# A graph network layer on one core: last node layer column-tiled, orders on ScalarE and VectorE changed, node halves four groups behind

## The diff under test

1. The last layer is swapped: `wn2_sb` is stationary and the hidden tile moves. The two 512-node parts (`w`) go to partitions 0 to 63 and 64 to 127 of the PSUM tile `ps_msg`, as two column tiles of the array. The tile is shared in time with the edge messages.
2. VectorE adds `bn2` (now a column) and the turned nodes `node_t` in one instruction (`sum_nodes`); TensorE transposes the sum back (`turn_back`), and `bn_stats` and the subtraction read the result in PSUM. The tile `y` and its two additions are gone; `node_t` has two slots.
3. `LAG` is 4 in place of 5, and SyncE's waits and order follow. On VectorE `make_rec` comes before `make_onehots`, and statistics and normalising are one step later; on ScalarE the second ReLU of a half comes last in its step.
4. The first `make_picks`, `make_receivers_low` and `halve_receivers` stand ahead of the branch. TensorE gets `stay_warm` matmuls, whose results nobody reads: 36 at its start and 20 ahead of the turning of the group with 2 * i + s == 3.

```diff
-    LAG = 5
-    KNOWN_GROUPS = LAG - 3
+    LAG = 4
+    KNOWN_GROUPS = LAG - 2
...
-        LAST = (NPAIRS - 1 + LAG) // 2
+        LAST = (NPAIRS + 1 + LAG) // 2
...
+            def stay_warm(bank, n):
+                for k in range(n):
+                    pe.matmul(bank[:, (k % U) * P:(k % U + 1) * P], ident[:, :], ident[:, :], start=True, stop=True)
...
-            def new_nodes(h, w, first):
-                pe.wait_ge(n_relu, 2 * h + w + 1)
-                if w == 0 and not first:
-                    pe.wait_ge(n_added, h)
+            def new_nodes(h):
+                pe.wait_ge(n_relu, 2 * h + 2)
                 for u in range(U):
-                    mm = pe.matmul(ps_new[:, (w * U + u) * D:(w * U + u + 1) * D],
-                                   nhid[:, w, u * P:(u + 1) * P], wn2_sb[:, :], start=True, stop=True)
+                    for w in range(2):
+                        mm = pe.matmul(ps_msg[w * D:(w + 1) * D, u * P:(u + 1) * P], wn2_sb[:, :],
+                                       nhid[:, w, u * P:(u + 1) * P], start=True, stop=True)
                 mm.then_inc(n_new, 1)
+
+            def turn_back(h, first):
+                pe.wait_ge(n_summed, h + 1)
+                if not first:
+                    pe.wait_ge(n_centered, h)
+                for u in range(U):
+                    t = pe.transpose(ps_new[:, u * P:(u + 1) * P], sum_t[:, u * P:(u + 1) * P], ident[:, :])
+                t.then_inc(n_back, 1)
...                 # TensorE, step(i)
                         if has_half(i, s, -1):
-                            new_nodes(h - 1, 1, False)
+                            pe.wait_ge(rec_made, 2 * i + s if edges_too else EG)
+                            new_nodes(h - 1)
...
                         if turned_ahead(i + s, 1 - s):
+                            if 2 * i + s == 3:
+                                stay_warm(ps_new, 20)
                             turn_group(i + s, 1 - s)
                         if edges_too:
+                            if has_half(i, s, -1):
+                                pe.wait_ge(n_summed, h)
                             message_edges(i, s)
+                        if has_half(i, s, -1):
+                            turn_back(h - 1, half_is(i, s, 1))
                         if nodes_too:
                             add_messages(i, s, 1)
-                            new_nodes(h, 0, first)
...                 # ScalarE, step(i)
+                        if has_half(i, s, -2):
+                            root_nodes(h - 2, half_is(i, s, 2))
...
-                        if has_half(i, s, -1):
-                            root_nodes(h - 1, half_is(i, s, 1))
                         if nodes_too:
-                            relu_nodes(2 * h, 0, first)
-                            relu_nodes(2 * h + 1, 1, first)
+                            relu_nodes(h, 0, first)
                         if has_half(i, s, -2):
-                            store_half(h - 2, 1 - s)
+                            store_half(h - 2, s)
                         if edges_too:
                             stage_ahead_fast(i, s)
...
                         if s == 1 and has_edges(i + 1):
                             halve_receivers(i + 1)
+                        if nodes_too:
+                            relu_nodes(h, 1, first)
...                 # VectorE
-                dve.tensor_tensor(y[:, :, :].rearrange("p w (u d) -> p w u d", u=U),
-                                  ps_new[:, :].rearrange("p (w u d) -> p w u d", w=2, u=U),
-                                  xt[:, slot, :, :, :].rearrange("p u w d -> p w u d"), ALU.add).then_inc(n_added, 1)
-                dve.wait_ge(n_added, h + 1)
-                dve.tensor_tensor(by_row, by_row, bn2_b[:, :].unsqueeze(1).to_broadcast([P, 2 * U, D]), ALU.add)\
-                   .then_inc(n_biased, 1)
+                dve.scalar_tensor_tensor(out=sum_t[:, :], in0=ps_msg[:, :], scalar=bn2_c[:, 0:1], in1=node_t[:, slot, :],
+                                         op0=ALU.add, op1=ALU.add).then_inc(n_summed, 1)
...
-                    st = dve.bn_stats(stats[:, u, :], by_row[:, u, :])
+                    st = dve.bn_stats(stats[:, u, :], ps_new[:, u * D:(u + 1) * D])
...                 # VectorE, step(i)
+                        if has_half(i, s, -2):
+                            node_stats(h - 2, half_is(i, s, 2))
                         if has_half(i, s, -1):
-                            add_nodes(h - 1, s, half_is(i, s, 1))
-                        if s == 0 and has_edges(i):
+                            sum_nodes(h - 1, 1 - s, half_is(i, s, 1))
+                        if s == 0 and has_edges(i) and not is_first(i):
                             make_receivers_low(i)
                         if s == 1 and has_edges(i + 1):
                             make_picks(i + 1)
-                        if has_half(i, s, -1):
-                            norm_nodes(h - 1, s, i - 3)
-                        if has_half(i, s, 1):
-                            make_onehots(h + 1, s, i - 2)
+                        if has_half(i, s, -2):
+                            norm_nodes(h - 2, s, i - 3)
                         if has_edges(i):
                             make_rec(i, s)
+                        if has_half(i, s, 1):
+                            make_onehots(h + 1, 1 - s, i - 2 + s)
```

More of the change, by code:

```diff
@@ L138, in gnn_resnorm @@
         bn1_c = sb("bn1_c", [P, 1])
-        bn2_b = sb("bn2_b", [P, D])
+        bn2_c = sb("bn2_c", [P, 1])
         end_ids = sb("end_ids", [P, EG, 2, U], I32)
@@ L184, in gnn_resnorm @@
         aggt = sb("aggt", [P, 4, U * H])
-        node_t = sb("node_t", [P, U * P])
+        node_t = sb("node_t", [P, 2, U * P])
         nhid = sb("nhid", [P, 2, U * P])
-        y = sb("y", [P, 2, U * D])
+        sum_t = sb("sum_t", [P, U * P])
         stats = sb("stats", [P, 2 * U, 6])
@@ L297, in gnn_resnorm @@
         n_new = sem("n_new")
-        n_added = sem("n_added")
-        n_biased = sem("n_biased")
+        n_summed = sem("n_summed")
+        n_back = sem("n_back")
         n_stats = sem("n_stats")
@@ L306, in gnn_resnorm @@
         n_normed = sem("n_normed")
-        NWEIGHTS = 16
+        NWEIGHTS = 17
         block = ctx.enter_context(nc.Block())
@@ L433, in _ @@
                          (be2_c[:, :], be2.rearrange("(d o) -> d o", o=1)),
-                         (bn2_b[:, :], bn2.rearrange("(a d) -> a d", a=1).to_broadcast([P, D]))):
+                         (bn2_c[0:D, :], bn2.rearrange("(d o) -> d o", o=1)),
+                         (bn2_c[D:2 * D, :], bn2.rearrange("(d o) -> d o", o=1))):
                 sp.dma_start(w, a).then_inc(s_weights, 16)
@@ L495, in load_x @@
                     if reused:
-                        sp.wait_ge(n_added, h - 1)
+                        sp.wait_ge(n_turned, h - 1)
                     load_x_of_half(sp, h, slot)
@@ L505, in step @@
                             first = first_edges(h + 1)
[L507 to L511, removed]
+                        if load_next:
+                            load_x(h + 1, 1 - s, not (half_is(i, s, -1) or half_is(i, s, 0)))
+                        if not (isinstance(i, int) and not 0 < i <= EPAIRS):
+                            sp.wait_ge(rec_out[s], 16 * i + 16 * (s == 1 and isinstance(i, int) and i == EPAIRS))
                             sp.sem_inc(sp_passed, 1)
                         if load_next:
-                            load_windows(h + 1, first, s, not (half_is(i, s, -1) or half_is(i, s, 0)))
+                            load_windows(h + 1, first, 1 - s, not (half_is(i, s, -1) or half_is(i, s, 0)))
                         if has_edges(i + 1):
@@ L787, in turn_x, with hide_x @@
                 t.then_inc(n_turned, 1)
-            def hide_x(h, first):
+            def hide_x(h, slot, first):
                 pe.wait_ge(node_copied, h + 1)
@@ L853, in step @@
                         if has_half(i, s, -1):
-                            new_nodes(h - 1, 1, False)
+                            pe.wait_ge(rec_made, 2 * i + s if edges_too else EG)
+                            new_nodes(h - 1)
                         if nodes_too:
-                            pe.wait_ge(x_in[1 - s], 32 * (i - 2 + s))
-                            turn_x(h, 1 - s, first)
+                            pe.wait_ge(x_in[s], 32 * (i - 1))
+                            turn_x(h, s, first)
                         if edges_too and s == 0:
@@ L862, in step @@
                         if nodes_too:
-                            hide_x(h, first)
+                            hide_x(h, s, first)
                             add_messages(i, s, 0)
                         if turned_ahead(i + s, 1 - s):
+                            if 2 * i + s == 3:
+                                stay_warm(ps_new, 20)
                             turn_group(i + s, 1 - s)
                         if edges_too:
+                            if has_half(i, s, -1):
```

(119 more changed lines are left out.)

22 lines of the change are left out of this document (7 added, 15 removed).

## The computation

```python
edge_in = concatenate([edges, x[dst], x[src]], axis=-1)
new_edges = relu(edge_in @ We1 + be1) @ We2 + be2
agg = segment_sum(new_edges, dst, 100000)
node_in = concatenate([agg, x], axis=-1)
new_nodes = relu(node_in @ Wn1 + bn1) @ Wn2 + bn2
out = layernorm(x + new_nodes)          # per node, over 64 features
```

## The kernel as it stood

| | |
|---|---|
| median of 3 runs | 923.45 us (918.51 to 923.74) |
| profiled execution, its time | 924.15 us |
| profiled execution, its span | 922.4 us |
| PE busy | 882.3 us (96%), 7789 instructions |
| PEld busy | 794.3 us (86%) |
| DVE busy | 775.4 us (84%), 2818 instructions |
| ACT busy | 448.4 us (49%) |
| POOL busy | 615.4 us (67%) |
| chain that ended last | PE 92%, DVE 5%, issue 2% |
| DMA | 195.25 MB, mean 212 GB/s |

### One profiled run, no edit

One profiled execution on the slowest core, in us unless ns is written; L12 is line 12 of the kernel. 1 busy time (PEld: TensorE's weight loads), 2 busy tenths in 40 slices (PEclk: granted clock), 3 DMA queues, 4 the chain that ended last, 5 costly groups with the idle time before them and its releaser, 6 DMA issues.

```text
span 922.4 us, 30212 instructions
## 1 busy us (share of the span) xinstructions
PE 882.3 (96%) x7789; PEld 794.3 (86%) x7789; DVE 775.4 (84%) x2818; ACT 448.4 (49%) x888; POOL 615.4 (67%) x604
## 2 busy tenths in 40 slices
PE   2779999999999999999999999999999999999985
PEld 2568998998998998999999899899899899899885
DVE  7326988888988988888888888898898898888887
ACT  1224545545554555555555554554555455555432
POOL 6676777777677677677767767767767767777300
PEclk9969999999999999999999999999999999999998
DMA  4477899899989989889989889988989989989763
GB/s 107 103 179 171 221 219 233 225 218 242 222 222 236 222 219 235 224 218 233 225 220 235 226 223 229 228 221 224 230 223 224 235 221 221 235 224 227 194 157 96
DMA packets 384826, 195.25 MB, mean 212 GB/s; under 512 B 186377, under 2 KB 362561, under 8 KB 384801
## 3 DMA queue, kind: packets, MB, share of 16 engines
q1 hardware_dynamic: 253447, 110.84, 51.0%
q10 hardware_dynamic: 112538, 64.83, 23.4%
q0 software_dynamic: 18816, 19.31, 10.4%
HBM read 143.04 MB, written 51.80 MB: 211 GB/s over the span
## 4 chain that ended last, share of the span: by engine, by line
PE 92%; DVE 5%; issue 2%; ACT 0%; DMA 0%; ACTq 0%; DVEq 0%; SPq 0%
PE ps_nh L825 20%; PE ps_new L803 17%; PE ps_nh L795 10%; PE ps_msg L776 9%; PE ps_s L727 7%; PE ps_eh L744 5%; PE ps_node L785 5%; PE ps_eh L764 3%; PE ps_eh L758 3%; PE ps_er L736 3%; PE ps_er L714 2%; PE ps_s L758 2%; PE ps_eh L745 1%; PE ps_eh L746 1%; PE ps_s L716 1%
## 5 line engine op out<-in xcount | busy, mean ns | idle before, releaser
L605 POOL DMA_INDIRECT edge_recv<-in_x,gather_ids x196 | 198.1, 1011 | 125.7 <-PE ps_s L716 74.2
L609 POOL DMA_INDIRECT sender<-in_x,gather_ids x196 | 214.1, 1092 | 59.7 <-issue 47.2
L614 POOL DMA_INDIRECT edge_recv<-in_x,gather_ids x196 | 201.3, 1027 | 62.1 <-issue 61.5
L825 PE MATMUL ps_nh<-onehot,windows 128*128 128x128 f32 x1568 | 216.3, 281 | 0.0
L825 PEld LDWEIGHTS ps_nh<-onehot,windows 128*128 128x128 f32 x1568 | 189.9, 191 | 11.9
L803 PE MATMUL ps_new<-wn_sb,nhid 128*128 128x64 f32 x1568 | 196.7, 269 | 0.9 <-ACT nhid L1008 0.3
L1008 ACT ACTIVATE nhid<-ps_nh,bn_c 128x512 f32<-128x512 f32 x196 | 134.4, 687 | 129.6 <-PE ps_nh L825 124.5
L803 PEld LDWEIGHTS ps_new<-wn_sb,nhid 128*128 128x128 f32 x1568 | 190.2, 192 | 1.9 <-ACT nhid L1008 1.8
L1287 DVE TENSOR_TENSOR y<-ps_new,xt 128x512 f32<-128x512 f32 x98 | 67.3, 687 | 63.2 <-PE ps_new L803 63.1
L1338 DVE TENSOR_TENSOR onehot<-place,in_block 128x1024 f32<-128x1024 f32 x98 | 119.9, 1223 | 0.0
L795 PEld LDWEIGHTS ps_nh<-node_t,wn_xx 64*128 64x128 f32 x1568 | 95.4, 188 | 21.6 <-issue 17.0
(11 more groups left out here) (127 smaller groups left out, 1226.6 us busy)
## 6 DMA issues: line engine op xcount, KB each, us to landing
windows<-messages SPq DMA_DIRECT2D x784, 65.0 KB
messages<-rec ACTq DMA_DIRECT2D x97, 260.0 KB
xt<-in_x SPq DMA_DIRECT2D x195, 128.0 KB
out<-res ACTq DMA_DIRECT2D x97, 256.0 KB
xwin<-in_x SPq DMA_DIRECT2D x196, 96.0 KB
rel_b<-rels SPq DMA_DIRECT2D x49, 256.0 KB
edge_recv<-in_edge_attr ACTq DMA_DIRECT2D x97, 128.0 KB
edge_recv<-in_x,gather_ids POOLq DMA_INDIRECT x392
```

The costliest lines, as they stand in the source:

```text
L605: pool.indirect_dma_start(out=edge_recv[:, s, u, D:2 * D], out_offset=None, in_=x, in_offset=bass.IndirectOffsetOnAxis(ap=gather_ids[:, s, ...
L609: pool.indirect_dma_start(out=sender[:, s, u * D:(u + 1) * D], out_offset=None, in_=x, in_offset=bass.IndirectOffsetOnAxis(ap=gather_ids[: ...
L614: pool.indirect_dma_start(out=edge_recv[:, s, u, D:2 * D], out_offset=None, in_=x, in_offset=bass.IndirectOffsetOnAxis(ap=gather_ids[:, s, ...
L825: mm = pe.matmul(ps_nh2[w][:, :].rearrange("p (u b r) -> p b u r", u=U, b=U)[:, b, :, :], windows[:, 1 - s, U * w + b, 0:H], onehot[:, 1 - ...
```

## On the chip

Change in run time: +1.6%.

| | before | after |
|---|---|---|
| median, same chip | 920.98 us (4 runs, 918.28 to 923.74) | 937.94 us (4 runs, 932.56 to 941.11) |
| ratio | | 1.0159, 95% interval 1.0121 to 1.0196 (the medians alone: 1.018) |
| profiled execution, its time | 924.15 us | 932.56 us |
| profiled execution, its span | 922.4 us | 930.8 us |
| PE busy | 882.3 us | 869.2 us |

What follows compares the result with a forecast made beforehand. TensorE was taken to bound the loop, with only the DMA share of 0.91 near. 923.5 - 28 (TensorE) + 8 (waits) - 5 - 5 (ends, clock) gave about 893, set to 890 us as waits may partly hide; range 868 to 908.

Steps and rivals of the forecast that it cites:

- The loop gains what TensorE's stream loses, as long as nothing makes it wait.: Steady loop: TensorE, busy all 370.00 us, sets the pace, so time cut from its stream comes off, barring waits.
- waits 0.1 us a half, 8 us in all: Loop: new waits of new_nodes for both ReLUs and message_edges for the sum, some from DMA, give back 8 us.
- The overlap of the two column halves: Last layer on TensorE: column halves overlap as hide_x's row halves do, costing 1.0 to 1.1 us, not 1.8.
- The forecast of the other side: Last layer: column halves run in sequence, still 1.8 us, transposes add 47 us; about 960 us; slower by over 1%: 0.09.
- The saving on TensorE, 0.2 to 0.35 us a half, taken as 28 us,: Last layer plus four transposes back (0.48 us) against the old 1.8 us: 22 to 34 us saved over 98 halves.
- Waits from DMA running near its limit: Steady loop, DMA share 0.91: some of the 8 us of waits comes from DMA running closer to its limit.
- VectorE below TensorE: Steady loop: VectorE, at 326.13 us, loses one addition of 512 columns a half and stays below TensorE.
- The ends, 5 us for one half less and 5 us for the clock,: Kernel's ends: one node half less alone, 6.4 us less a longer last chain, gives 5; higher clock gives 5.
- The reason given for the start: Between 50 and 70 us: filling the gap ahead keeps the clock above 0.57, worth up to 6.4 us, taken as 5.

## Review

### Why the prediction was wrong: the loop gained less on TensorE than a wait gave back

Forecast were 890 us (868 to 908) for a kernel of 923.45 us; measured were 937.94 us against 920.98 us on the same chip, 1.6% slower. A pair below is two groups of edges, one turn of the loop.

**Main cause.** With the node halves four groups behind in place of five, SyncE waits for the message store of a group that lies one group nearer, then issues eight window loads in 4.1 us and only behind them the loads of xwin, the windows of `x` for the receivers. These land late; ScalarE's copy of xwin waits for them (50.2 us in all) and in the changed order stands ahead of the second ReLU of a node half; TensorE's last layer waits for that ReLU (39.5 us), and the next message store is issued behind it. This ring holds up the loop: 17.90 us for a pair of groups in place of 17.52, 16.9 us over 44 pairs. From 130 to 870 us TensorE stood still 28.6 us, 28.5 us of them in that wait for the ReLU; the ring closed through the message store in about every second pair. With the second ReLU put ahead of the copy and nothing else changed, the kernel took 916.96 us, 0.8% faster than before (ratio 0.9923, 0.9895 to 0.9951). With the lag put back to five, and with it SyncE's waits and order, it took 925.8 us, no different from before (ratio 1.0007). The change is slower by the two together: the lag, with SyncE's order, makes the loads late, and ScalarE's order passes it on.

**"The loop gains what TensorE's stream loses, as long as nothing makes it wait."** The condition is the step that failed. The forecast gave waits 0.1 us a half, 8 us in all (98 halves of 0.1 us are 9.8), and looked for them at the ReLUs and the sum on their own terms. It did not follow the one wait that the lag moves, SyncE's for the message store, through the queue behind it. In the kernel before, that queue waited 0.4 us in all for message stores; after, 23.5 us.

**The overlap of the two column halves** held: 16 instructions in 1.02 us, where 1.0 to 1.1 us were forecast. The Trainium skill, page "TensorEngine Tiling (Array Packing)", section "When to Use Tiling", names just this, swapping stationary and moving operand with two column tiles where the moving side has at most 64 columns; the trace agrees, with 1.02 us a half against 2 x 0.84 us before. The forecast of the other side, that they would run one after the other (960 us), did not come, though the time did end on that side.

**The saving on TensorE, 0.2 to 0.35 us a half, taken as 28 us,** was at the low end (98 times 0.2 us are 20 us, where the forecast's span began at 22). Old: 2 x 0.84 = 1.68 us from start to start. New: 1.02 + 0.44 = 1.46 us. That is 0.22 us a half, 22 us over 98 halves. Over the whole stretch it is less: 711.4 us busy of 740 at 17.90 us a pair are 17.21 us a pair, 0.31 us less than before and not 0.44. The term was raised by a mean of weight-load times (0.97 us for eight) that the start-to-start spacing did not bear out. Even with the ring open the loop gave back nearly all of it: 17.48 us a pair against 17.52, where 0.44 us less was to be had. There the weight load of the last layer waited for the second ReLU, 17.6 us in 44 waits, 0.4 us in almost every pair. With the transposes of the next node half put between ReLU and last layer the time stayed at 917.92 us (ratio 0.9923 again), and the wait went on to the edge copies, which stand behind the ReLU on ScalarE.

**Waits from DMA running near its limit** did not come: the share fell from 0.91 to 0.89, and with the ReLU first it was 0.90 to 0.91 at a faster loop. In the ring single transfers counted: a message store of 260 KB took 3.64 and 4.12 us, the xwin loads landed 3.53 us after the last was issued.

**VectorE below TensorE** held: it was busy 290.61 us of 370, and 326.13 before.

**The ends, 5 us for one half less and 5 us for the clock,** came to 3.6 us at the end and 4.9 us up to group 9, close in sum. The halves that stand alone take 915.36 - 908.54 = 6.82 us in place of 6.42 us. The reason given for the start was not borne out, so its size was met by luck: the granted clock did rise from 0.57 to 1.00 between 50 and 70 us, but it fell to 0.74 between 25 and 50 us, and without the unread matmuls it was still 0.91 between 50 and 70 us, with the first node half turned at 53.34 us against 53.44 us. What does make the start shorter was not tried by itself; it was not the lag alone, as with the lag back at five group 9 came at 93.22 us, 7.6 us earlier than before.

**Open:** what bounds the loop at about 17.4 us once the ring is open. One candidate is the way from TensorE over ScalarE and back, with the waits of 0.4 us a pair just named; TensorE was busy there for 366.10 of 370 us. SyncE's queue, which went from load to load through a pair of 17.46 us at a lag of five, is another; it had 36% of the chain of waits with the ReLU put first and 21% with those transposes put between as well, at the same pace. The run meant to relieve it had ScalarE issue the node loads and was slower, 953.92 us, by a wait of its own: these loads went out later and landed 4.55 us after their issue.

### What to carry to other kernels

When a change brings a consumer one step nearer to a producer in DRAM, write down the ring (store, wait on the issuing queue, the issues that stand behind that wait, landing, use, next store) and compare its length with the pace, before counting what the engines save. In an engine's order, an instruction that waits for a load should not stand ahead of one that the busiest engine waits for. A queue that issues for several consumers makes them all as late as its latest wait; taking one load to the front of it, or to another engine, moved the lateness to the next consumer here.

### What the runs showed of the hardware

- A load issue on SyncE's queue had a spacing of 0.52 us for 65 KB (471.35, 471.87, ...), eight of them 4.1 to 4.26 us.
- Unread matmuls did not only raise the clock: with 36 of them at the start (10.5 us, then gaps) the granted clock was 0.85 before 25 us and 0.74 between 25 and 50 us, without them 1.00 and 1.00; full is 2.4 GHz, the lower level 1.2. The later fall was not always so deep: with the same matmuls it was 0.70 to 0.74 in four kernels, 0.88 with the xwin loads first and 0.99 with the node loads issued by ScalarE.
- Column-tiled matmuls of 128x64 weights ran in pairs at the pace of the row-tiled ones of this kernel: 16 in 1.02 us against 16 in 0.99 to 1.10 us.
